# Two transformer layers on one core: the last context turn, two expert steps and the next batch's first rows moved within the first layer's order

### What is the reference?

```python
xn = _layernorm(x)
s = _L0_attn_ref(xn, ...)          # rotary, causal, 32 heads of 8, softmax, times Wo
# _L0_ffn_ref: t = rms-normalised xn, the four best of 16 experts, gates by softmax
h = einsum('mh,eoh->emo', t, w1) + b1
act = a * sigmoid(1.702 * a) * (b + 1)   # a, b: clipped even and odd columns of h
y = einsum('emi,edi->emd', act, w2) + b2
x = x + s * _silu(xn + sum over chosen experts of gate * y)
# the second layer: attention with 16 heads of 16, a gated net with integer weights
```

### Which lines change?

`turn_context(3)` on TensorE comes right after the next batch's projection instead of two ticks later, and `normalise(3)` on VectorE comes ahead of the first half's stacking. `EXPERTS_AT` takes two steps more before the key scores and two fewer in the tail. The turn and copy of a batch's first rows are done as a step at the end of the batch before (for batch 1, in the last routing step of batch 0), and the gathers go one further ahead.

```diff
--- before.py
+++ after.py
@@ -172,9 +172,9 @@
     HALF = KEY_PAIRS // 2
 
     HEAD_TICKS, TAIL_TICKS = 4, 8
-    EXPERTS_AT = {0: 1, 1: 1, 2: 1, 4: 1, 7: 2, 9: 1, 11: 1, 13: 2, 15: 1, 17: 1, 19: 2, 21: 1, 23: 1, 25: 2,
-                  29: 2, 31: 2, 33: 1, 36: 1, 39: 2, 42: 1, 43: 1, 45: 2, 48: 1, 50: 1, 53: 2, 56: 1, 59: 1,
-                  62: 2, 63: 2, 64: 2, 65: 2, 67: 2, 69: 2}
+    EXPERTS_AT = {1: 1, 2: 1, 4: 1, 7: 2, 9: 1, 11: 1, 13: 2, 15: 1, 17: 1, 19: 2, 21: 1, 23: 1, 25: 2, 27: 1, 28: 1,
+                  29: 4, 33: 2, 36: 1, 39: 1, 41: 2, 43: 1, 45: 1, 48: 2, 51: 1, 54: 1, 57: 2, 60: 1,
+                  61: 1, 62: 2, 63: 1, 64: 1, 65: 2, 66: 2, 68: 1, 69: 1}
 
     ROUTE_AT = {0: 1, 1: 1, 2: 2, 3: 2, 4: 1, 6: 1, 8: 1, 10: 1, 33: 1, 40: 1, 45: 1, 46: 1, 56: 1, 61: 1, 65: 1, 70: 1}
 
@@ -334,7 +334,6 @@
                     yield
 
                 def experts():
-                    yield
                     for k in range(blocks + 1 if blocks else 0):
                         if k < blocks:
                             yield
@@ -434,6 +433,9 @@
                 pool.wait_ge(s["picked"], 1 + 1)
                 gather(0, 0)
                 gather(1, 1)
+                pool.wait_ge(s["rows_turned"], 1 + 1)
+                pool.wait_ge(gathered[0], 16)
+                gather(2, 0)
                 yield
 
             def head():
@@ -442,7 +444,7 @@
 
             def batch(b, first, pairs, blocks):
                 last = blocks == BLOCKS - (B - 2) * BPB
-                ahead = 0 if last else 2
+                ahead = 0 if last else 3
 
                 def attention():
                     for _ in range(30):
@@ -475,15 +477,13 @@
                             pool.wait_ge(gathered[k % 2], 16 * (pairs + k // 2 + 1))
                             gather(first + k + 2, k % 2)
 
-                    gather_ahead(0)
-                    yield
                     for k in range(blocks + 1):
                         if k < blocks:
                             yield
                         if k >= 1:
                             yield
                         if k < blocks:
-                            if k + 1 < blocks:
+                            if k + 1 < blocks or not last:
                                 gather_ahead(k + 1)
                             yield
                         if k >= 1:
@@ -553,8 +553,20 @@
                         ins = pe.matmul(YB[:, 0:BLOCKS], lanes[c % 4][:, k, :], numbers[:, c % 4, k, :],
                                         start=(c == 0 and k == 0), stop=(c == CHUNKS - 1 and k == TOPK - 1))
                     ins.then_inc(s["onehot_used"], 1)
-                    if c % 4 == 3:
-                        yield
+                    if c % 4 == 3 and c < CHUNKS - 1:
+                        yield
+                pe.wait_ge(s["experts_turned"], 1)
+                pe.wait_ge(s["experts_known"], 1)
+                turn_rows(0, 0, 0)
+                yield
+
+            def turn_rows(first, pairs, k):
+                n = first + k
+                pe.wait_ge(gathered[k % 2], 16 * (pairs + k // 2 + 1))
+                pe.wait_ge(s["rows_cols"], 1 + n)
+                for c in range(KC):
+                    ins = pe.transpose(TB[:, c * P:(c + 1) * P], rows_in[:, k % 2, c * P:(c + 1) * P], m["ident"][:])
+                ins.then_inc(s["rows_turned"], 1)
 
             def turn_xn(b):
                 pe.wait_ge(s["xn_made"], 1 + QT * b + QT)
@@ -708,19 +718,9 @@
                                             start=(i == 0), stop=(i == QT - 1))
                     ins.then_inc(s["s_psum"], 1)
                     yield
+                    yield
 
                 def experts():
-                    def turn_rows(k):
-                        n = first + k
-                        pe.wait_ge(gathered[k % 2], 16 * (pairs + k // 2 + 1))
-                        pe.wait_ge(s["rows_cols"], 1 + n)
-                        for c in range(KC):
-                            ins = pe.transpose(TB[:, c * P:(c + 1) * P], rows_in[:, k % 2, c * P:(c + 1) * P], m["ident"][:])
-                        ins.then_inc(s["rows_turned"], 1)
-
-                    if blocks:
-                        turn_rows(0)
-                    yield
                     for k in range(blocks + 1 if blocks else 0):
                         n = first + k
                         if k < blocks:
@@ -746,8 +746,8 @@
                             ins.then_inc(s["act_turned"], 1)
                             yield
                         if k < blocks:
-                            if k + 1 < blocks:
-                                turn_rows(k + 1)
+                            if k + 1 < blocks or not last:
+                                turn_rows(first, pairs, k + 1)
                             yield
                         if k >= 1:
                             e = expert[(k - 1) % 2]
@@ -806,7 +806,13 @@
                     act.activation(part, part, ACT.Copy, scale=m["token_no"][:, c:c + 1]).then_inc(s["numbers_made"], 1)
                     if c % 4 == 3:
                         yield
-                yield
+                copy_rows(0)
+                yield
+
+            def copy_rows(n):
+                act.wait_ge(s["rows_turned"], 1 + n + 1)
+                act.wait_ge(s["hidden"], 1 + n)
+                act.activation(rowsT, TB[:, 0:KC * P], ACT.Copy).then_inc(s["rows_cols"], 1)
 
             def copy_xn(b):
                 act.wait_ge(s["xn_turned"], 1 + b + 1)
@@ -881,15 +887,6 @@
                     act.activation(ctx_sb[:].rearrange("p i n -> p (i n)"), PAIR[1], ACT.Copy).then_inc(s["ctx_out"], 1)
 
                 def experts():
-                    def copy_rows(k):
-                        n = first + k
-                        act.wait_ge(s["rows_turned"], 1 + n + 1)
-                        act.wait_ge(s["hidden"], 1 + n)
-                        act.activation(rowsT, TB[:, 0:KC * P], ACT.Copy).then_inc(s["rows_cols"], 1)
-
-                    if blocks:
-                        copy_rows(0)
-                    yield
                     for k in range(blocks + 1 if blocks else 0):
                         n = first + k
                         if k < blocks:
@@ -903,8 +900,8 @@
                             act.activation(actT, YB[:, D:D + KC * P], ACT.Copy).then_inc(s["act_cols"], 1)
                             yield
                         if k < blocks:
-                            if k + 1 < blocks:
-                                copy_rows(k + 1)
+                            if k + 1 < blocks or not last:
+                                copy_rows(first + k + 1)
                             yield
                         if k >= 1:
                             act.wait_ge(s["y_psum"], 1 + n)
@@ -1158,10 +1155,10 @@
                     if not last:
                         rotate(c, b + 1, 0)
                     yield
+                    normalise(3)
                     if not last:
                         stack(c, b + 1, 0)
                     yield
-                    normalise(3)
                     if not last:
                         rotate(c, b + 1, 1)
                     yield
```

### What did one profiled run look like?

How to read it: one execution, slowest core, us unless ns; L and a number is a source line. 1 busy time by engine, 2 the same in 40 slices (tenths; PEclk the granted TensorE clock), 3 DMA queues, 4 the chain that set the end, 5 groups by cost and what they waited for, 6 DMA issues and landing times. The chain is left out here.

```text
span 1144.8 us, 18470 instructions
## 1 busy us (share of the span) xinstructions
PE 968.1 (85%) x5203; PEld 599.3 (52%) x5204; DVE 664.7 (58%) x1676; ACT 430.4 (38%) x854; POOL 316.4 (28%) x559
## 2 busy tenths in 40 slices
PE   1966889889889889889889885199999999999997
PEld 0633544544544544544544542066766767677665
DVE  7675743653753753653653642656758667686762
ACT  2334334344344344344334332024344343444333
POOL 5014343243243243234234225411122111221000
PEclk9975999999999999999999996589999999999999
DMA  8530111111111111111111114201011101110000
GB/s 290 225 149 1 47 39 38 46 38 37 46 38 37 46 38 37 43 41 35 41 39 37 46 31 154 63 23 31 27 41 33 32 28 33 42 33 28 19 10 11
DMA packets 36749, 59.32 MB, mean 52 GB/s; under 512 B 7072, under 2 KB 30688, under 8 KB 36208
## 3 DMA queue, kind: packets, MB, share of 16 engines
q1 hardware_dynamic: 28224, 26.59, 7.1%
q0 software_dynamic: 6864, 18.75, 5.9%
q10 hardware_dynamic: 1632, 13.63, 3.0%
HBM read 41.45 MB, written 16.91 MB: 51 GB/s over the span
## 5 line engine op out<-in xcount | busy, mean ns | idle before, releaser
L1180 DVE TENSOR_SCALAR expert_work<-bank 128x256 f32<-128x256 f32 x79 | 33.6, 425 | 232.9 <-PE bank L737 232.9
L737 PE MATMUL bank<-large,expert_work 128*128 x316 | 154.1, 611 | 0.0
L1134 DVE TENSOR_REDUCE nmax<-ring 128x2 f32<-128x512 f32 (+1 forms) x192 | 120.1, 683 | 2.6 <-PE ring L619 1.5
L853 ACT ACTIVATE shared<-ring 128x1024 f32<-128x1024 f32 x96 | 97.0, 1024 | 49.4 <-PE ring L677 31.7
L380 POOL COPY rows_no<-block_tokens 128x1 uint32 (+1 forms) x79 | 14.6, 184 | 305.4 <-PE bank L718 293.2
L898 ACT ACTIVATE expert_work<-expert_work 128x256 f32<-128x256 f32 x79 | 33.0, 417 | 167.1 <-DVE expert_work L1180 167.1
L1562 PE MATMUL bank<-xnT,large 128*128 128x256 f32 (+1 forms) x384 | 92.9, 381 | 0.0
L757 PE MATMUL bank<-w,expert_work 128*128 x316 | 88.9, 406 | 0.0
L384 POOL DMA_INDIRECT rows_in<-normed_rows,rows_no x79 | 83.9, 1062 | 17.0 <-issue 11.9
L737 PEld LDWEIGHTS bank<-large,expert_work 128*128 128x128 f32 x316 | 60.1, 199 | 48.6 <-issue 41.7
L461 POOL TENSOR_SCALAR_AFFINE_SELECT shared<-shared 128x512 f32<-128x512 f32 (+1 forms) x96 | 83.2, 882 | 0.0
(11 more groups left out here) (250 smaller groups left out, 2040.4 us busy)
## 6 DMA issues: line engine op xcount, KB each, us to landing
expert_rows<-expert_work SPq DMA_DIRECT2D x79, 128.0 KB, 1.7
large<-in_w ACTq DMA_DIRECT2D x2, 4096.0 KB, 19.6
w<-in_w ACTq DMA_DIRECT2D x2, 2048.0 KB, 10.7
attention_rows<-s_sb SPq DMA_DIRECT2D x9, 256.0 KB, 2.1
large<-attention_rows SPq DMA_DIRECT2D x9, 256.0 KB, 2.7
normed_rows<-w SPq DMA_DIRECT2D x8, 256.0 KB, 17.2
out_x<-dout SPq DMA_DIRECT2D x8, 256.0 KB, 2.2
shift<-nmaxT SPq DMA_DIRECT2D x96, 6.0 KB
```

Source lines behind the costliest of these rows:

```text
L737: ins = pe.matmul(HB[:], rowsT[:, c * P:(c + 1) * P], w1[:, c, bass.ds(e * 2 * I, 2 * I)], start=False, stop=(c == KC - 1))
L853: act.activation(dst, PAIR[slot].rearrange("p (g n) -> p g n", g=2), ACT.Exp, scale=float(HD0) ** -0.5).then_inc(s["probs"], 1)
L1134: V.tensor_reduce(dst, src, AX.X, ALU.max, negate=True).then_inc(s["row_max"], 1)
```

### What were the times without the change?

| what | value |
|---|---|
| three runs | 1146.47, 1148.55 (median), 1152.01 us |
| profiled execution | 1146.5 us, span 1144.8 us |
| mean granted TensorE clock | 0.942 |
| busy: TensorE, VectorE, ScalarE, GpSimd | 85%, 58%, 38%, 28% of the span |
| TensorE from the first key scores of one looped batch to those of the next | 329.73 to 415.52 us |
| issue of one row gather on GpSimd (L384) | 1.06 us mean, 79 of them |

### What did the forecast say?

It took TensorE as the limit in the first layer's steady batches: 31 us gained in six batches and 3 us in the last, less about 6 us and 2 us once, leaves 26 us, giving 1122.5 us, range 1112 to 1138.

### What happened to the run time?

Change in run time: -1.6%.

The change made the kernel faster: 1130.09 us, median of four runs (1127.61 to 1132.60), against 1147.51 us before, four runs (1146.32 to 1152.01); ratio 0.9841, 95% interval 0.9803 to 0.9879. By the medians that is 17.4 us. The profiled execution took 1127.6 us, its span 1125.9 us against 1144.8 us, at a mean granted clock of 0.947 against 0.942.

The account below looks back on a forecast made before the run.

Parts of the forecast that it names:

- 3.2 us for the steps: Before the row maxima's turn, each batch: two moved expert products remove a 2.3 us wait and 0.9 us of slow clock.
- 0.5 us for the first rows: Next batch's first rows, turned early: about 0.5 us more saved a batch.
- normalising ahead of stacking: VectorE's tail: the output projection's 2.4 us wait goes, but 1.6 us more work follows the normalisation; 1.4 us stay won.
- VectorE's 2.59 us wait for a late hidden product: In the tail: VectorE no longer waits 2.59 us there, as the normalisation comes before stacking.
- the projection's 2.4 us wait: TensorE before the output projection, waiting for VectorE's last context normalisation: 2.4 us in each of six looped batches, to go.
- a new wait for stacking: TensorE before the next batch's turns: estimated 1 us a batch, as stacking, rotating and stacking all follow the normalisation.
- two steps less in the tail: TensorE's tail: two steps fewer to fill the time while VectorE stacks, rotates and stacks after the normalisation.
- 5.1 us a looped batch: Summed gain of a looped first-layer batch: about 5.1 us, making 31 us in six batches.
- The first gather: Batch 0, once: the first rows' turn makes TensorE wait for the first gather, a cost of about 6 us.
- The 2 us for the gates in the last batch: Last batch, once: the gates come ahead of its normalisations, a cost of about 2 us.
- The 3 us of gain in the last batch: Last batch: a gain of 3 us, added to the 31 us of the six batches.
- The rival: Stacking wait 4 us a batch with slow clock behind, first gather stalls 10 us: 1156 us; slower by over 0.5%: 0.05.

### Why was the prediction right in direction and range, and too high in its sum?

- **The main cause.** Four expert steps run ahead of the first layer's key scores instead of in its tail. They fill the 2.3 us in which TensorE waited for VectorE's last row maxima, and they keep the clock up behind it. Together with the first rows turned early that is 3.58 us of each looped batch. About 0.5 us of it is the first rows: from a batch's first turn to the turn of the maxima it was 30.61 us with the new step table alone and 30.09 us with the whole change. The new step table put alone into the kernel before gave 1128.89 us, against 1130.09 us for the whole change and about 1148 us before; with the old table put back into the change the 2.3 us wait returned in all six batches and the kernel took 1139.88 us. The prediction had 3.2 us for the steps and 0.5 us for the first rows: 3.7 us for 3.58 us measured.
- **The tail: about the right size, by a wrong reason in part.** The prediction named two things, normalising ahead of stacking and the end of VectorE's 2.59 us wait for a late hidden product. It took the projection's 2.4 us wait as gone, a new wait for stacking as 1 us, and 1.4 us as won. The tail lost 1.62 us of waiting, and the new wait was 0.96 us. The order did little of this: with only the old order put back the tail, from the second context to the next batch's first turn, took 17.59 us, with the whole change 17.45 us, and in both the first turn waits for VectorE's last stacking. What shortened it is that the last block's hidden product now stands ahead of the next batch's projection, so that VectorE no longer waits for it late in the tail. With the new table alone, in the old order, the projection did not wait; with the order moved and the old table kept, VectorE still waited 3.02 us for that product and the projection 1.3 us. The prediction also counted two steps less in the tail; four went, 3.46 us of TensorE's work.
- **The step that failed: nothing was charged for the new places of the steps among the key scores.** The prediction summed 5.1 us a looped batch; 3.44 us were measured, in the period from one batch's first key scores to the next's. The missing 1.7 us are the stretch from the first key scores to the second context, 30.04 us instead of 28.28 us: TensorE waited 3.21 us for other engines in it, 1.65 us before. At two places an expert block's second product follows the turn of its activated columns with only the turn of the next rows between, and waits 0.90 and 0.81 us for ScalarE, which is busy with an exponential of 1.01 us and only then copies the turned columns; before, no wait of that product there was over 0.25 us. With those sixteen steps at their old ticks and all else changed the stretch was 28.27 us, the period 80.57 us, and the kernel took 1117.91 us. Then the gain is 85.79 - 80.57 = 5.22 us a batch, which is the 5.1 us that were forecast.
- **The costs that come once.** The first gather was forecast at 6 us: TensorE waited 5.98 us for it, and batch 0's tail grew by 4.44 us, since part of that time had been waited out before. The kernel with only the new table, where the turn stays at the head of the batch, had no such wait. The 2 us for the gates in the last batch did not come: from the last batch's second context to its output projection it was 18.05 us, 18.08 us before. The 3 us of gain in the last batch were 3.64 us.
- **The sum.** 26 us were forecast, 17.4 us measured by the medians. The key-score stretch took 6 x 1.76 = 10.6 us that nothing in the sum stood for; that the time fell short by less is owed in part to the 2 us for the gates that did not come and to batch 0, which grew by 4.20 us up to the next key scores where 6 us were charged. The rival, 4 us of waiting for stacking in each batch and a stall of 10 us for the first gather, did not come about: they were 1 us and 5.98 us.

### What carries over to other kernels?

When steps of one stream are woven between those of another, price every new place, not only the gap that is to be filled: a step that needs another engine's copy of the step just before it must have independent work between. A wait is not always cured where it shows: here the output projection's wait went with the late product that held VectorE up, and the reordering made for it earned about 0.1 us a batch. Where a table is moved as a whole, put its parts back one at a time: one part cost 12 us of what the rest had won.

### What did the runs show of the hardware that was not expected?

The granted clock of TensorE falls in some batches and not in others behind the same small waits. In the kernel with only the new table, one batch ran its key scores with this clock (windows view: stretch, length and busy us with instruction counts of TensorE, its weight loads, VectorE, ScalarE and GpSimd, then granted clock, DMA share, GB/s):

```profile
243.50:246.00 2.50, 2.34 (x16) 1.26 (x16) 1.18 (x3) 1.55 (x3) 0.00 (x0) 1.00 0.04 12
246.00:249.00 3.00, 2.82 (x13) 1.63 (x13) 0.42 (x1) 3.00 (x5) 2.00 (x6) 0.71 0.14 46
249.00:252.00 3.00, 2.67 (x8) 1.21 (x8) 0.00 (x0) 1.48 (x3) 2.02 (x4) 0.50 0.29 87
252.00:255.00 3.00, 3.00 (x8) 0.91 (x6) 0.51 (x2) 0.05 (x1) 1.28 (x3) 0.66 0.00 0
255.00:258.00 3.00, 1.99 (x12) 1.26 (x10) 1.10 (x3) 1.88 (x5) 1.55 (x4) 1.00 0.00 0
```

0.50 is the lower of the two levels, 1.2 GHz, and 1.00 is 2.4 GHz. Just before the fall TensorE had waited only 0.16 and 0.18 us between score matmuls, and 0.58 us some 5 us earlier; the next batch had waits of 0.17, 0.18 and 0.59 us at the same places and kept the full clock. The four matmuls of the second product took 1.91 us in the one and 1.03 us in the other, and the stretch to the first context 16.75 us and 13.68 us. The Trainium skill, "TensorE: Matmul & The Clock Gate", Part 1, says that a monitor gates the clock by how busy the engine has lately been; the trace agrees as far as this fall stands behind waits, and it shows that equal waits do not always bring one. Among the key scores such falls cost 1.5 to 3.1 us a batch. The kernel before shows the same behind longer waits. Behind its six waits of 2.40 us at the output projection the granted clock of the next 3 us fell to 0.57 to 0.72 three times (the eight matmuls then took 2.51 to 3.41 us) and stayed at 1.00 three times (1.99 us). Behind its six waits of 2.3 us at the row maxima it fell in five looped batches and stayed at 1.00 in one, where the stretch to the first key scores took 3.79 us instead of 4.91 to 5.00 us. Such falls probably make the spread of the kernel with only the new table: its two runs near 1124 us had mean clocks of 0.953 and 0.955, the two near 1134 us 0.947 and 0.945, and the four slow periods of the profiled one add 9.0 us. In the kernel with the steps among the key scores at their old ticks the looped periods, 80.57 to 80.64 us, show none.
